# Experts' loop on TensorE: the second product placed directly behind the first, and tokens, bias and transposes across in one run behind it

## The chip, the cores and the metric

The program runs on one core of one Trainium2 chip. The metric is the device time of one execution in microseconds (us). TensorE (PE in the profile) multiplies, and its weight loads have a row of their own (PEld); VectorE is DVE, ScalarE ACT, GpSimd POOL; SyncE (SP) issues most of the transfers. TensorE writes its products to PSUM, in eight banks; a matmul's stationary operand is loaded into the array first, the moving operand is streamed through it.

## The reference, cut to what matters

One decoder layer on a batch of 4 sequences of 512 tokens, 256 wide: a recurrent mixer with an MLP, a causal cross attention with 16 heads, and a feed-forward layer of 48 experts. The change is in the experts alone:

```
logits = xf @ Wr.T
vals, idx = jax.lax.top_k(logits.T, cap)
w = jax.nn.softmax(vals, axis=-1)
xg = xf[idx]
h = jax.nn.gelu(jnp.einsum('ecd,esdm->ecsm', xg, W1) + b1[:, None], approximate=False)
y = jnp.einsum('ecsm,esmk->ecsk', h, W2) + b2[:, None]
y = y.reshape(E, cap, D) * w[..., None]
out = jnp.zeros_like(xf).at[idx.reshape(-1)].add(y.reshape(-1, D))
```

E is 48, cap 64. Each expert takes its 64 best tokens (256 values each), multiplies them with four 256x256 blocks of W1 (1024 hidden values for each token), adds b1, applies gelu, multiplies each 256 of the hidden values with a 256x64 block of W2, adds b2, weighs the rows and adds them to the output.

## The kernel before

Everything up to the experts (mixer, attention, router) is in front of the change and the same in both kernels. The experts come in 24 pairs. One pair's 2 x 64 tokens fill the 128 partitions. A loop goes over the pairs; on TensorE it has five steps for a pair, each a small function:

- `tokens(p)` (L1979 to L1985): two transposes of the gathered rows `xg` into PSUM bank 0. ACT copies them to `xgT` (L1561).
- `first(p)` (L1987 to L2001): the first product, eight matmuls with 512 moving columns. The two experts of the pair work side by side, each in 64 columns of the array (128 x 64 stationary); banks 1 and 2. Each matmul of f32 shows as two in the trace, so sixteen. ACT copies bank 1 (L1567), DVE bank 2 (L1290), to `HB`.
- `across(p)` (L2003 to L2012): eight transposes of `HB`, banks 3 and 4. DVE adds b1 on the way out (L1297, two halves) and ACT applies gelu in place (L1572, two halves), which gives `hb`.
- the bias: one bf16 matmul with 256 columns (L2023) that writes b2 to bank 5 or 6. Its stationary operand has six rows (6 x 128): b2 is kept in three bf16 pieces for each of two experts.
- `second(p)`: the bias and then the second product (L2029), sixteen matmuls of 64 moving columns, again 128 x 64 stationary, which add to the same bank; 32 rows in the trace. DVE weighs the result (L1308), POOL scatters it with adding transfers (L853), and gathers the rows of pair p + 6 (L835).

The names in the trace are those of the memory behind: `xg` lies in `wkv_s` or `wq_s`, `HB`, `hb`, `xgT` and the pieces of b2 in `X`, the weighed rows in `row` or `wo_s`, the weights in `ring_a` or `arena`.

The order is written out by hand on each engine; semaphores join the engines. On TensorE, step p of the loop is: `first(p + 1)`, `tokens(p + 2)`, the bias and `second(p)`, `across(p + 1)`. Six steps are unrolled in a loop that runs three times, and the last six are written out behind it. Step 22 has no tokens, and step 23 is eight matmul rows that add kept results (L2039), then the bias and `second(23)`. Then come the rest of the kept results (L2039) and sums with an identity (L2044), which close the output.

The weights of a pair are 2048 KB (W1) and 512 KB (W2). They lie in a ring of six slots and one spare for pair 23. SP refills a slot in this order: wait for the end of `first(p)`, issue W1 of p + 6 (L525), wait for the end of `second(p)`, issue W2 of p + 6 (L528) and its b2 (L651). All of these stand in one queue, so W1 of the next pair is issued behind the wait for `second(p)`.

In front of the loop stand `tokens(0)`, `first(0)`, `tokens(1)`, `across(0)`.

Of the kernel before, what the change touches and what calls it, by code (L numbers as in the profile page):

```python
# [15 lines left out]
B, T, D = 4, 512, 256  # L16
# [23 lines left out]
NP = E // 2  # L40
RING = 6
# [90 lines left out]
def build(nc, x, ctx_in, w_in, w_gate, w_out, coupling, w_mlp1, w_mlp2, w_q, w_kv, w_o, w_r,  # L132
# [7 lines left out]
    with stack:  # L140
# [6 lines left out]
        def signal(name, per, unit=1):  # L147
            return Signal(sem(name), per, unit)
# [4 lines left out]
        def bank(n, k=1):  # L153
            return PS[:, n * 512:(n + k) * 512]
# [31 lines left out]
        def carve(n):  # L186
# [38 lines left out]
              for n in range(2)]  # L225
# [57 lines left out]
        pair_of = yr[0:2 * NPC, 2432:2496].bitcast(BF16)  # L283
# [4 lines left out]
        b2_s = [x_flat[0:2 * NPC, 2048 + n * D:2048 + n * D + D // 2].bitcast(BF16)  # L288
                for n in range(RING)]
# [109 lines left out]
        b_ring = [signal(f"b_ring{n}", 1, 16) for n in range(RING)]  # L399
# [17 lines left out]
        yws = signal("yws", 2)  # L417
# [71 lines left out]
        early = [(name, 0, k) for name in ("query_in", "key") for k in range(KT)]  # L489
        middle = [("split_k", 0, 0), ("query", 0, 0), ("query", 0, 1), ("split_q", 0, 0)]  # L490
        late = [(name, 0, k) for *_, name, k, ahead in IN_TIME if name == "value" and ahead > 0]
        finish = [(name, B - 1, k) for *_, name, k, ahead in IN_TIME if ahead < 0]

        halves = (slice(0, NK), slice(NK, P)), (slice(NK, P), slice(0, NK))
# [1115 lines left out]
        def _(pe):  # L1610
# [368 lines left out]
            def tokens(p, u, r):  # L1979
                pe.wait_ge(gathered[u], 16 * (r + 1))  # L1980
                pe.wait_ge(xge.s, xge.before(p, 1))
                for k in range(KT):
                    mm = pe.transpose(bank(0)[:, k * P:(k + 1) * P],
                                      xg[u][:, k * P:(k + 1) * P], ident[:])
                mm.then_inc(xgt.s, 1)  # L1985

            def first(p, u, r):  # L1987


                pe.wait_ge(xge.s, xge.now(p, 1))  # L1990
                pe.wait_ge(w1_ring[u].s, w1_ring[u].now(r, 1))
                for n in range(2):

                    pe.wait_ge((hea, hed)[n].s, (hea, hed)[n].before(p, 1))
                    for k in range(KT):
                        for e in range(2):
                            mm = pe.matmul(bank(1 + n)[CAP * e:CAP * (e + 1), :],  # L1997
                                           xgT[:, k, CAP * e:CAP * (e + 1)],
                                           w1_of[u][:, e, k, n * 512:(n + 1) * 512],
                                           start=(k == 0), stop=(k == KT - 1))  # L2000
                    mm.then_inc(h1m.s, 1)  # L2001

            def across(p):  # L2003

                for a in range(2):
                    pe.wait_ge((hea, hed)[a].s, (hea, hed)[a].now(p, 1))
                    pe.wait_ge(hbs.s, hbs.before(p, a + 1))
                    for c in range(4):
                        n = 4 * a + c
                        mm = pe.transpose(bank(3 + a)[:, c * P:(c + 1) * P],  # L2010
                                          HB[:, n * P:(n + 1) * P], ident[:])
                    mm.then_inc(htm.s, 1)  # L2012

            def second(p, u, r, weights=None):


                pe.wait_ge(b_ring[u].s, b_ring[u].now(r, 1))
                y = bank(5 + u % 2)
                v, filling = weights or (u, r)
                pe.wait_ge(w2_ring[v].s, w2_ring[v].now(filling, 1))  # L2020
                pe.wait_ge(gel.s, gel.now(p, 2))
                pe.wait_ge(yws.s, p + 1)
                pe.matmul(y[:, 0:D], pair_of, b2_s[u], start=True, stop=False,  # L2023
                          skip_group_check=True)
                for sl in range(S):
                    for m in range(M2 // P):
                        c = sl * (M2 // P) + m
                        for e in range(2):
                            mm = pe.matmul(y[CAP * e:CAP * (e + 1), sl * KO:(sl + 1) * KO],  # L2029
                                           hb[:, c * P + CAP * e:c * P + CAP * (e + 1)],  # L2030
                                           w2_of[v][:, e, sl, m, :], start=False,
                                           stop=(m == M2 // P - 1), skip_group_check=True)
                mm.then_inc(y2m.s, 1)

            def kept_part(p, tile):

                b, t = tile // TT, tile % TT
                opens = p == NP - KEPT and t % 2 == 0
                return pe.matmul(final_sum(b, t), chosen[p - NP + KEPT][:, tile, :], ye[p % RING],  # L2039
                                 start=opens, stop=(tile < TT and p == NP - 1), skip_group_check=True)  # L2040
# [8 lines left out]
            tokens(0, 0, 0)  # L2049
            first(0, 0, 0)  # L2050
            tokens(1, 1, 0)
            across(0)
            with pe.Fori(0, NP // RING - 1) as r:
                for u in range(RING):
                    p = r * RING + u
                    v = (u + 1) % RING
                    first(p + 1, v, r + (u + 1) // RING)
                    tokens(p + 2, (u + 2) % RING, r + (u + 2) // RING)
                    second(p, u, r)
                    across(p + 1)  # L2060
            r = NP // RING - 1
            for u in range(RING):
                p = NP - RING + u
                if p + 1 < NP:
                    first(p + 1, *((u + 1, r) if p + 1 < NP - 1 else (RING, 0)))
                if p + 2 < NP:
                    tokens(p + 2, (u + 2) % RING, r + (u + 2) // RING)
                if p == NP - 1:
                    pe.wait_ge(yws.s, NP - KEPT + 3)
                    pe.wait_ge(hot, 2)  # L2070
                    for tile in range(TT):
                        kept_part(NP - KEPT, tile)
                second(p, u, r, (RING, 0) if p == NP - 1 else None)
                if p + 1 < NP:
                    across(p + 1)

            for tile in range(TT, B * TT):
# [67 lines left out]
```

## Time and profile before

| what | value |
|---|---|
| median of 3 runs | 666.74 us (664.8 to 667.35) |
| the profiled execution | 666.3 us, its span 664.6 us |
| TensorE busy in the span | 577.7 us (87%) |
| experts' loop, 482 to 625 us | TensorE busy 142.66 of 143.00 us, granted clock 1.00 |
| weight transfers, 504 to 618 us | 396 GB/s |
| indirect transfers of POOL (gathers and scatters) | 6.03 MB |

The span is the time from the first to the last instruction; 1.7 us of the execution lie around it. The profile was taken of one execution, and times within it are counted from the span's start. A start-to-start distance on TensorE tells more than the duration of a row, since matmuls overlap each other. DMA share is the mean busy share of the 16 DMA engines.

### The profile page before, as it was taken

To read this page: it belongs to the slowest core of one execution; us is meant where nothing else is said; L and a number is where in the kernel's file an instruction comes from. 1 tells how busy PE (TensorE), PEld (TensorE's weight loads), DVE (VectorE), ACT (ScalarE), POOL (GpSimd) and SP (SyncE) were. 2 spreads that over 40 slices of the span, in tenths; PEclk is the share of its full clock that TensorE was granted. 3 is DMA by queue.
4 is the path that set the end of the run, shared out by engine and by line. 5 is a ranking of instruction groups with operands and counts; after the bars stand their busy time and mean duration, and the time that the engine had idled before them with its cause. 6 is when DMAs were issued, how large, how long until landed. Compare 5 with 4: busy or idle time off the path is not lost.

```text
span 664.6 us, 11020 instructions
## 1 busy us (share of the span) xinstructions
PE 577.7 (87%) x3848; PEld 334.2 (50%) x3848; DVE 383.4 (58%) x802; ACT 274.8 (41%) x455; POOL 188.4 (28%) x232
## 2 busy tenths in 40 slices
PE   6699999999979879999999978860499999999994
PEld 3457667574844445555455544330145545545581
DVE  5884654443266767795687768059733334334655
ACT  3142341514126666666767656510043233333304
POOL 2152213142232112222212223110233454452233
PEclk9799999999999899999999999995599999999998
DMA  8796000010640362066114651039179999999873
GB/s 264 230 375 217 2 0 0 0 64 15 211 127 1 119 170 61 1 195 176 44 48 140 216 232 64 1 119 418 61 243 376 394 394 391 404 395 393 279 277 126
DMA packets 43583, 120.38 MB, mean 181 GB/s; under 512 B 6212, under 2 KB 28308, under 8 KB 40468
## 3 DMA queue, kind: packets, MB, share of 16 engines
q1 hardware_dynamic: 38372, 113.20, 47.0%
q0 software_dynamic: 4320, 6.03, 4.1%
q10 hardware_dynamic: 848, 0.60, 0.3%
q8 instruction: 24, 0.39, 0.3%
q14 instruction: 19, 0.16, 0.1%
HBM read 95.88 MB, written 21.83 MB: 177 GB/s over the span
## 4 chain that ended last, share of the span: by engine, by line
PE 75%; DVE 12%; ACT 7%; issue 3%; POOL 1%; DMA 1%; DVEq 0%; ACTq 0%; POOLq 0%; SPq 0%
PE PS L1997 13%; PE PS L1668 8%; PE PS L1677 8%; PE PS L1833 5%; PE PS L1753 4%; PE PS L1820 4%; PE PS L1794 4%; PE PS L2029 4%; PE PS L2010 4%; DVE Mx L1123 3%; PE PS L1772 2%; ACT arena L1488 2%; PE PS L2039 2%; PE PS L1790 2%; PE PS L1745 2%
## 5 line engine op out<-in xcount | busy, mean ns | idle before, releaser
L1123 DVE TENSOR_REDUCE Mx<-PS 128x1 f32<-128x384 f32 (+3 forms) x176 | 103.6, 634 | 39.1 <-PE PS L1794 38.1
L1500 ACT ACTIVATE arena<-PS 128x512 f32<-128x512 f32 (+1 forms) x176 | 90.3, 559 | 48.2 <-PE PS L1820 46.7
L795 POOL TENSOR_SCALAR_AFFINE_SELECT arena<-arena 128x512 f32<-128x512 f32 x64 | 40.9, 639 | 164.3 <-ACT arena L1500 164.3
L1820 PE MATMUL PS<-arena 108*128 108x512 bf16 (+3 forms) x256 | 61.7, 303 | 13.2 <-ACT arena L1500 5.9
L1794 PE MATMUL PS<-arena 96*128 96x128 bf16 (+3 forms) x256 | 62.6, 302 | 0.0
L1668 PE MATMUL PS<-arena 128*128 128x512 f32 x128 | 56.1, 594 | 3.2 <-ACT arena L1410 1.6
L1677 PE MATMUL PS<-arena 128*128 128x256 f32 x256 | 55.9, 379 | 0.0
L1617 PE MATMUL PS<-ident,identb 128*128 128x512 bf16 x82 | 25.0, 453 | 33.2 <-DVE Y L1248 29.3
L1290 DVE COPY X<-PS 128x512 f32<-128x512 f32 x24 | 16.6, 691 | 62.2 <-PE PS L1997 62.2
L1677 PEld LDWEIGHTS PS<-arena 128*128 128x128 f32 x256 | 48.6, 190 | 6.5
L1572 ACT ACTIVATE X<-X 128x512 f32<-128x512 f32 x48 | 29.4, 630 | 52.5 <-DVE X L1297 52.5
L1833 PE MATMUL PS<-arena 128*32 128x128 f32 (+3 forms) x512 | 47.1, 441 | 1.0 <-POOL arena L795 1.0
L1790 PE MATMUL PS<-causal,identb 128*128 128x128 bf16 (+2 forms) x176 | 43.9, 249 | 3.9 <-DVE Mx L1123 1.8
L1488 ACT ACTIVATE arena<-PS 12x1024 bf16<-12x1024 bf16 x32 | 30.8, 1009 | 38.8 <-PE PS L1804 38.7
L1997 PE MATMUL PS<-ring_a,X 128*64 128x512 f32 x192 | 43.8, 599 | 0.5 <-ACT X L1561 0.5
L1997 PE MATMUL PS<-arena,X 128*64 128x512 f32 x192 | 43.9, 599 | 0.0
L1820 PEld LDWEIGHTS PS<-arena 108*128 108x128 bf16 x256 | 21.5, 97 | 41.6 <-issue 13.5
L1668 PEld LDWEIGHTS PS<-arena 128*128 128x128 f32 x128 | 24.2, 190 | 32.4 <-issue 31.8
L1410 ACT ACTIVATE arena<-PS,vec 128x512 f32<-128x512 f32 x16 | 11.4, 775 | 62.9 <-PE PS L1626 62.9
L1297 DVE TENSOR_TENSOR X<-PS,Y 128x512 f32<-128x512 f32 x48 | 31.0, 686 | 10.5 <-PE PS L2010 9.3
L853 POOL DMA_INDIRECT sums<-row x14 | 22.3, 1593 | 47.5 <-DVE row L1308 47.5
L715 POOL TENSOR_SCALAR ve<-mv 128x4 f32<-128x4 f32 x16 | 3.9, 244 | 100.4 <-DVE mv L922 91.6
(212 smaller groups left out, 971.6 us busy)
## 6 DMA issues: line engine op xcount, KB each, us to landing
ring_a<-experts SPq DMA_DIRECT2D x12, 2048.0 KB, 15.6
arena<-experts SPq DMA_DIRECT2D x12, 2048.0 KB, 16.8
arena<-pieces SPq DMA_DIRECT2D x192, 64.0 KB, 2.3
ring_a<-experts SPq DMA_DIRECT2D x12, 512.0 KB, 14.8
sums<-zrow SPq DMA_DIRECT2D x3, 2048.0 KB, 20.3
arena<-experts SPq DMA_DIRECT2D x12, 512.0 KB, 16.1
pieces<-arena SPq DMA_DIRECT2D x4, 768.0 KB, 4.1
pieces<-ring_a SPq DMA_DIRECT2D x4, 768.0 KB, 3.7
```

The source lines that it names most:

```text
L795: pool.affine_select(out=pb[j % 2][:, :, 0:P], in_=pb[j % 2][:, :, 0:P], compare_op=ALU.is_ge, fill=0.0, base=0, pattern=[[0, GH], [1, P]] ...
L1123: dve.tensor_reduce(Mx[:, g % 2, i, heads[0]:heads[-1] + 1], bank(score_banks[(g * NSH + u) % 3])[:, 0:len(heads) * w] .rearrange("p (h n) ...
L1297: dve.tensor_tensor(hb[:, a * 512:(a + 1) * 512].rearrange("p (c n) -> p c n", c=8), bank(3 + a).rearrange("p (c n) -> p c n", c=8), b1_s[ ...
L1488: act.activation(QTs[SK:SX, GH * g + 2 * m:GH * g + 2 * m + 2, :], wide(spare(0).bitcast(BF16)[SK:SX, 0:T], 2), ACT.Copy)\
L1500: act.activation(pb[j % 2][:, heads[0]:heads[-1] + 1, 0:w], bank(exp_banks[(g * NSH + n) % 2])[:, 0:len(heads) * w] .rearrange("p (h n) -> ...
L1668: mm = pe.matmul(bank(HIDDEN[m % 4]), wm1_s[:, k, m * P:(m + 1) * P], xT2[:, k, :], start=(k == 0), stop=(k == KT - 1))
L1677: mm = pe.matmul(PS[:, 6 * 512 + t * D:6 * 512 + (t + 1) * D], hid[:, m, t * P:(t + 1) * P], wm2_s[:, m, :], start=(m == 0), stop=(m == MT ...
L1790: pe.matmul(o[:, 0:len(heads) * w].rearrange("p (h n) -> p h n", h=len(heads)) [:, :, i * P:w], identb[:], wide(causal[:], len(heads)), st ...
L1794: mm = pe.matmul(o[:, a * w:(a + 1) * w], QTs[0:SK, g * GH + h, i * P:(i + 1) * P], KTs[0:SK, g * GH + h, 0:w], start=False, stop=True, sk ...
L1820: mm = pe.matmul(bank(exp_banks[(g * NSH + n) % 2])[:, a * w:(a + 1) * w], KTs[0:SX, g * GH + h, j * P:(j + 1) * P], QTs[0:SX, g * GH + h, ...
L1833: mm = pe.matmul(bank(6)[VW * h:VW * (h + 1), j * P:T], Vb[:, j, g * GH + h, :], pb[j % 2][:, h, 0:T - j * P], start=(j == 0), stop=(j == ...
L1997: mm = pe.matmul(bank(1 + n)[CAP * e:CAP * (e + 1), :], xgT[:, k, CAP * e:CAP * (e + 1)], w1_of[u][:, e, k, n * 512:(n + 1) * 512], start= ...
```

## The change

`second` loses its bias, which becomes a function of its own, `second_bias`. Step p of the loop becomes: `first(p + 1)`, `second(p)`, `tokens(p + 2)`, `second_bias(p + 1)`, `across(p + 1)`. So the bias is written for the next pair, a step ahead, and `second_bias(0)` is added in front of the loop. DVE, ACT, POOL and SP are unchanged.

```diff
+            def second_bias(p, u, r):
+
+                pe.wait_ge(b_ring[u].s, b_ring[u].now(r, 1))
+                pe.wait_ge(yws.s, p + 1)
+                pe.matmul(bank(5 + u % 2)[:, 0:D], pair_of, b2_s[u], start=True, stop=False,
+                          skip_group_check=True)
+
             def second(p, u, r, weights=None):
 
-
-                pe.wait_ge(b_ring[u].s, b_ring[u].now(r, 1))
                 y = bank(5 + u % 2)
                 v, filling = weights or (u, r)
                 pe.wait_ge(w2_ring[v].s, w2_ring[v].now(filling, 1))
                 pe.wait_ge(gel.s, gel.now(p, 2))
-                pe.wait_ge(yws.s, p + 1)
-                pe.matmul(y[:, 0:D], pair_of, b2_s[u], start=True, stop=False,
-                          skip_group_check=True)
...
             tokens(1, 1, 0)
+            second_bias(0, 0, 0)
             across(0)
...
                     first(p + 1, v, r + (u + 1) // RING)
+                    second(p, u, r)
                     tokens(p + 2, (u + 2) % RING, r + (u + 2) // RING)
-                    second(p, u, r)
+                    second_bias(p + 1, v, r + (u + 1) // RING)
                     across(p + 1)
...
-                if p + 2 < NP:
-                    tokens(p + 2, (u + 2) % RING, r + (u + 2) // RING)
                 if p == NP - 1:
...
                 second(p, u, r, (RING, 0) if p == NP - 1 else None)
+                if p + 2 < NP:
+                    tokens(p + 2, (u + 2) % RING, r + (u + 2) // RING)
                 if p + 1 < NP:
+                    second_bias(p + 1, u + 1, r)
                     across(p + 1)
```

How the instructions stand on TensorE, first in the middle of the loop (L1997 is `first`, L1983 `tokens`, L2023 or L2018 the bias, L2029 or L2031 the second product, L2010 `across`; REGISTER_ALU and ISA rows prepare a wait):

```order
 L1997 MATMUL PS<-arena,X 64x512 x8
+L2026 REGISTER_ALU
+L2031 MATMUL PS<-ring_a,X 64x64 x16
 L1983 MATMUL PS<-ident,wq_s 128x128 x2
-L2021 REGISTER_ALU
-L2023 MATMUL PS<-X,Y 128x256
-L2029 MATMUL PS<-ring_a,X 64x64 x16
+L2018 MATMUL PS<-X,Y 128x256
 L2007 ISA
 L2010 MATMUL PS<-ident,X 128x128 x4
```

The second product has moved up past the tokens to stand behind the first; the bias stays between tokens and `across`, with what was the second product gone from behind it.

At the end of the loop on TensorE, steps 22 and 23, before:

```order
L1997 MATMUL PS<-arena,X 64x512 x8
L2023 MATMUL PS<-X,Y 128x256
L2029 MATMUL PS<-arena,X 64x64 x16
L2010 MATMUL PS<-ident,X 128x128 x8
L2039 MATMUL PS<-row,ring_a 128x256 x4
L2023 MATMUL PS<-X,Y 128x256
L2029 MATMUL PS<-arena,X 64x64 x16
L2039 MATMUL PS<-row,ring_a 128x256 x28
```

and after (L2041 is what was L2039):

```order
L1997 MATMUL PS<-arena,X 64x512 x8
L2031 MATMUL PS<-arena,X 64x64 x16
L2018 MATMUL PS<-X,Y 128x256
L2010 MATMUL PS<-ident,X 128x128 x8
L2041 MATMUL PS<-row,ring_a 128x256 x4
L2031 MATMUL PS<-arena,X 64x64 x16
L2041 MATMUL PS<-row,ring_a 128x256 x28
```

The bias of pair 23 has left the place between the kept results and the last second product, and stands in front of the last `across`.

## Rows read from the trace of the kernel before

**Rows 1.** Chain of waits, one loop step: start us, us, what.

```profile
606.53 3.58 PE PS L1997 x16
610.11 0.37 PE PS L1983 x2
610.48 0.21 PE PS L2023
610.69 1.08 PE PS L2029 x32
611.78 1.02 PE PS L2010 x8
```

**Rows 2.** Timeline of TensorE, last and first matmuls of a step's parts: start, us, what.

```profile
559.39 0.59 PE L1997 MATMUL PS<-ring_a,X 128*64 128x512 f32 x1
559.91 0.33 PE L1983 MATMUL PS<-ident,wkv_s 128*128 128x128 f32 x1
...
560.08 0.27 PE L1983 MATMUL PS<-ident,wkv_s 128*128 128x128 f32 x1
560.28 0.28 PE L2023 MATMUL PS<-X,Y 6*128 6x256 bf16 x1
560.49 1.15 PE L2029 MATMUL PS<-arena,X 128*64 128x64 f32 x32
...
561.42 0.22 PE L2029 MATMUL PS<-arena,X 128*64 128x64 f32 x1
561.57 0.33 PE L2010 MATMUL PS<-ident,X 128*128 128x128 f32 x1
```

**Rows 3.** Timeline of TensorE in front of the loop: tokens(1), then across(0).

```profile
485.78 0.44 PE L1983 MATMUL PS<-ident,wkv_s 128*128 128x128 f32 x2
486.05 0.60 PE L2010 MATMUL PS<-ident,X 128*128 128x128 f32 x4
486.81 0.66 PE L2010 MATMUL PS<-ident,X 128*128 128x128 f32 x4 [0.15 <-DVE X L1290]
```

**Rows 4.** Timeline of weight loads within a first product.

```profile
558.53 0.14 PEld L1997 LDWEIGHTS PS<-ring_a,X 128*64 128x64 f32 x2 [0.28 <-issue]
558.96 0.14 PEld L1997 LDWEIGHTS PS<-ring_a,X 128*64 128x64 f32 x2 [0.28 <-issue]
```

**Rows 5.** Stretches: us, busy PE, PEld, DVE, ACT, POOL; PEclk, DMA share, GB/s.

```profile
492.00:494.00 2.00, 2.00 (x36) 1.62 (x32) 0.67 (x2) 0.00 (x0) 0.00 (x0) 1.00 0.46 137
504.00:618.00 114.00, 114.00 (x1096) 59.01 (x1095) 45.70 (x75) 40.16 (x73) 47.86 (x53) 1.00 1.04 396
```

**Rows 6.** The last W1 transfer (pair 22): issue, time to landing; TensorE at first(22).

```profile
L525 SPq DMA_DIRECT2D arena<-experts x1: 328/328/328, 587.5 to 587.5; - x1
DMA to landing us min/median/max: 29.2/29.2/29.2
...
618.99 3.65 PE L1997 MATMUL PS<-arena,X 128*64 128x512 f32 x16
```

**Rows 7.** Timeline of SP at the first refills: W2 of pair 6, W1 of pair 7.

```profile
492.89 0.33 SPq L528 DMA_DIRECT2D ring_a<-experts  x1
...
494.05 0.33 SPq L525 DMA_DIRECT2D ring_a<-experts  x1
```

**Rows 8.** Timelines of ACT and TensorE: gelu, copies of tokens, a product that waited.

```profile
556.85 1.23 ACT L1572 ACTIVATE X<-X 128x512 f32<-128x512 f32 x2 [2.26 <-DVE X L1297]
...
560.47 0.38 ACT L1561 ACTIVATE X<-PS 128x256 f32<-128x256 f32 x1 [1.48 <-PE PS L1983]
...
481.75 0.38 ACT L1561 ACTIVATE X<-PS 128x256 f32<-128x256 f32 x1 [4.45 <-PE PS L1983]
482.19 3.66 PE L1997 MATMUL PS<-ring_a,X 128*64 128x512 f32 x16 [0.47 <-ACT X L1561]
```

**Rows 9.** Behind the loop, timelines of DVE and TensorE: the last additions and sums.

```profile
648.32 1.23 DVE L1360 TENSOR_TENSOR X<-X,Y 128x1024 f32<-128x1024 f32 x1 [1.01 <-DMA X<-sums]
...
649.94 5.31 PE L2044 MATMUL PS<-X,ident 128*128 128x512 f32 x12
```

## The prediction

> **What bounds the kernel now.** I read the share of busy time by stretch first, then the chain of waits, then the timeline of TensorE at single boundaries, and last the transfers. From 504 to 618 us TensorE has no idle time at all (114.00 of 114.00 us, granted clock 1.00), and the transfers run at 396 GB/s with a DMA share of 1.04 [rows 5]. So two things are near their limit at once. The chain of waits stays on TensorE: one step is 3.58 + 0.37 + 0.21 + 1.08 + 1.02 = 6.26 us, without a wait between its five parts [rows 1]. What can be gained is therefore only in how TensorE's own instructions follow each other.
>
> The timeline shows that they don't follow at one pace. Within the first product, weights for the next matmul pair are loaded every 0.43 us [rows 4], so that is the pitch of a pair. The last pair starts at 559.39 and the first transpose behind it at 559.91: 0.52 us [rows 2]. Transposes go at 0.11 us: two steps from 485.78 to 486.05 are 0.27 us [rows 3], of which the first takes 0.17 (559.91 to 560.08) [rows 2]. From the second token transpose to the bias it is 0.20 instead of 0.11; from the last pair of the second product to the first transpose across 0.15 (561.42 to 561.57), where a pair's pitch is 0.06 (0.93 us for 15 steps from 560.49) [rows 2]; from the last transpose to the next first product 1.02 - 0.17 - 6 x 0.11 = 0.19 instead of 0.11 [rows 1 to 3]. So each change of part costs about 0.09 us ahead of it and about 0.05 behind it, in the first step of the new part. What changes each time is the array's shape in the row: 128*64, 128*128, 6*128, 128*64, 128*128. Where the shape stays, nothing is lost: tokens(1) and across(0) stand next to each other in front of the loop, and the step between them is at the pitch [rows 3].
>
> **The change part by part.** Call the parts F (first), T (tokens), B (bias), S (second), A (across).
>
> Before, a step has five boundaries: A|F, F|T, T|B, B|S, S|A. After, F and S stand together, both 128*64 and both f32, and the boundaries are A|F, S|T, T|B, B|A: four. Three of the four have a price in the rows: A|F and T|B are the same as before, S|T is like S|A (the same two shapes). B|A is in no row; the nearest is B|S, 0.21 us from bias to the next part, of which the bias itself takes a share that the rows don't divide; I take the same 0.21 and the usual 0.05 behind it. Could it be free? T|B is the same pair of shapes the other way round and costs 0.09, so I don't take that, but its end is another 0.15 us a step. F|S is not in the rows either. Its ends are nothing (the second product's first weights load during F's last pair, as F's own do) and 0.14 (they don't). I take nothing, by rows 4: the loads lie 0.43 us apart, take 0.14 each, and the matmuls keep the pitch of 0.43. So a step saves one boundary, 0.09 + 0.05, about **0.15 us** with rounding, and becomes 6.11 us.
>
> What else moves. S(p) now stands 0.37 + 0.21 = 0.58 us earlier in its step, so the wait for gelu(p) comes 0.58 us earlier, ahead of everything else of the step; gelu(p) ends at 558.08 [rows 8], and F(p + 1) of that step goes on to 559.91 [rows 2], so F hides it. T(p + 2) comes 1.0 us later, and ACT's copy of it with it, with F(p + 2) waiting for that copy: see the third rival. The wait of B(p + 1) for the weighed rows of pair p - 1 is a whole step old. Its wait for b2(p + 1) stands five steps behind the issue; that transfer is queued right behind W2(p + 1), which S(p + 1) needs two parts later anyway, and W1(p + 1), ahead of both in the queue, has let F(p + 1) go some 4.9 us before (F, S and T lie between). DVE weighs S(p) earlier, between its copy of bank 2 and the bias of b1, where it was idle. SP's wait for S(p) ends 0.58 us earlier, and so does every scatter on POOL.
>
> In front of the loop B(0) is added, 0.21 us and a boundary. A(0) waits there for DVE's copy until 486.81 anyway [rows 3], and B(0) fits ahead of that wait: nothing.
>
> **The sum, and the transfer that cuts it.** There are 21 steps from first(1) to first(22): 21 x 0.15 = 3.15 us, so F(22) would start at 618.99 - 3.15 = 615.84. But its weights are issued at 587.5 and land 29.2 us later, at 616.7 [rows 6]: before, that was 2.3 us of slack; now it is a wait. Would the landing move up too? Between 504 and 618 us the engines are full, so an earlier issue there buys nothing. But at 492 to 494 us they are nearly empty (137 GB/s, share 0.46) [rows 5], since SP holds W1(7) back, behind W2(6), until S(0) is done (issues at 492.89 and 494.05) [rows 7]. S(0) ends 0.58 us earlier, so W1(7) and all that is queued behind it can be up to 0.58 us earlier. Against it, TensorE's lead brings gathers and scatters forward that share the engines: 3 us of lead are half a step, with two transfers of 0.13 MB each (6.03 MB for 46 of them), half of it 0.13 MB or 0.3 us at 396 GB/s. The landing thus moves between 0 and 0.58 us; I take 0.3. F(22) starts at 616.4 instead of 618.99: **2.6 us** are left of 3.15 (2.3 to 2.85).
>
> Behind that: the step from F(22) to F(23) saves 0.15, the one from F(23) to A(23) 0.15. At the last second product the bias stood between the wait for gelu(23) and the product, for 0.21 us [rows 1]; it is now ahead of A(23), and 0.2 go. Sum 2.6 + 0.15 + 0.15 + 0.2 = 3.1 us. The rest of the chain is kept results and sums on TensorE. The last sums need the outputs that DVE adds; its last addition ends at 649.55, and TensorE, starting its last twelve rows at 649.94, needs it only after eight of them, 8 x 0.43 = 3.4 us on [rows 4, 9]: 3.8 us of margin, against at most 3.65 that TensorE gains. The last scatters also start earlier, so this doesn't become the bound, though only just.
>
> The profiled execution is 666.3 us (span 664.6), 0.4 below the median of 666.74 and within its runs. 666.3 - 3.1 = **663.2 us**.
>
> **The rivals.**
>
> First, the transfers don't cut: they run a little faster without a profile, or land earlier than I allow. Then all 3.15 + 0.5 = 3.65 us stay: 662.6 us. For it: the cut is only half a microsecond in 114 us of full transfers, 0.5%. Against: rows 6 and the full stretch in rows 5. The other way, a landing later by 1 us gives 664.2.
>
> Second, the boundary doesn't go: F|S costs as much as any other, and time stays at 666.3. The Trainium skill has a rule to that effect, in "TensorE: Matmul & The Clock Gate", section "The mechanism": weight loads overlap with running matmuls only where the row groups differ, and here F and S both use all 128 rows. By that rule the second product's first load would wait for F's last pair. This trace doesn't agree: 0.14 us of load for each pair lie within a pitch of 0.43 [rows 4], on the same 128 rows. As a mechanism from rows: F|S at 0.14 us takes back all 0.15 of a step, 22 times.
>
> Third, slower: F(p + 2) begins to wait for ACT's copy of the tokens. Before, 2.5 us lie from the second token transpose (560.08) to the next first product; after it is 0.20 + 0.21 + 1.02 = 1.43. ACT starts its copy 0.39 us behind that transpose and takes 0.38 (560.47) [rows 2, 8], and a first product that did wait started 0.06 us after such a copy (481.75 + 0.38 to 482.19) [rows 8]: 0.83 needed of 1.43. Each 0.1 us that the copy came later than 0.6 us over its present delay would cost 22 x 0.1 = 2.2 us; at 0.75 the gain is gone, at 0.9 the kernel is 3.3 us slower, 669.6. For it: ACT works in order, and the copy now stands nearer to its user. Against: ACT is idle for 1.48 us before it [rows 8].
>
> **How the numbers follow.** Half a per cent is 3.3 us, about what a measurement can tell from no change here. Forecast (the transfers cut, 662.9 to 663.5): 0.50, and since 3.1 us lie just inside half a per cent, I count 0.12 of it as faster and 0.38 as same. Transfers that don't cut, 662.6: 0.27, faster. A later landing, 664 to 665: 0.09, same. No boundary gone, 666.3: 0.08, same. Slower by the copy or by something not seen: 0.06. Faster 0.39, same 0.55, slower 0.06. For the range: below, 662.6 less what the runs shown spread around their median, 661.9; above, a late landing, 665.3; some 0.17 are left out, with the second and third rival.
>
> **What would show it.** In the profile of the changed kernel: a step of 6.11 us; no gap between L1997 and the second product, whose first weight load should lie in the last pair of the first; 0.15 us from the second product to the tokens; about 0.2 from the bias to the transposes. First(22) idle with a transfer of the weights as its releaser, and the slack of W1 falling by 0.15 us a step more than before. It is wrong if the step is 6.26 (no boundary gone), if it is under 6.0 (B|A free), if TensorE waits for ACT's copy in each step, or if the end waits for DVE's additions.

## The result and the profile after

The changed kernel takes 663.65 us (median of 15 runs, 661.33 to 666.84) beside 666.7 us for the kernel before: ratio 0.9966, 95% interval 0.995 to 0.9983. This ratio is not the quotient of the two medians, which is 0.9954 and lies within the interval. The forecast was 663.2 us. The profiled execution took 662.9 us, its span 661.2 us. It is 3.4 us shorter than that of before, but 0.81 of these lie ahead of first(0) (482.19 to 481.38), in front of the change.

The chain of waits of the kernel after shows one step of the loop; the columns are start us, us, what (L2031 is the second product, L2018 the bias; compare [rows 1]):

```profile
584.52 3.58 PE PS L1997 x16
588.10 0.93 PE PS L2031 x32
589.03 0.37 PE PS L1983 x2
589.40 0.21 PE PS L2018
589.61 1.02 PE PS L2010 x8
```

In this view, which cuts a part where the one before it ends, the second product alone is shorter, 0.93 instead of 1.08 us, and the sum is 6.11 instead of 6.26. By starts in TensorE's timeline the gain lies on both sides of the boundary that is gone:

```profile
584.45 3.65 PE L1997 MATMUL PS<-arena,X 128*64 128x512 f32 x16
587.93 1.10 PE L2031 MATMUL PS<-arena,X 128*64 128x64 f32 x32
588.96 0.44 PE L1983 MATMUL PS<-ident,wkv_s 128*128 128x128 f32 x2
```

The second product starts 3.48 us after the first, where the tokens started 3.58 after it (556.33 to 559.91), and the part behind it starts 1.03 us after its own start instead of 1.08 (560.49 to 561.57 in [rows 2]): 0.10 us ahead of the boundary and 0.05 behind it. The weight loads of the same place show the difference:

```profile
587.50 0.14 PEld L2031 LDWEIGHTS PS<-arena,X 128*64 128x64 f32 x2 [0.29 <-issue]
587.93 0.78 PEld L2031 LDWEIGHTS PS<-arena,X 128*64 128x64 f32 x24 [0.29 <-issue]
...
589.33 0.09 PEld L2018 LDWEIGHTS PS<-X,Y 6*128 6x128 bf16 x1 [0.17 <-issue]
589.54 0.85 PEld L2010 LDWEIGHTS PS<-ident,X 128*128 128x128 f32 x8
```

The second product's first weights are loaded at 587.50, 0.43 us ahead of its first matmul, while the last pair of the first product runs, as the first product's own were [rows 4]. Where the shape changes, the first load of a part has the start of the part's first matmul and is not ahead of it: 588.96 for the tokens, 589.33 for the bias, 589.54 for `across`. What holds the load back there, no run shows.

The feed, by the transfer of W1 for pair 22 and the start of first(22) in the timeline, which answer to [rows 6]:

```profile
L525 SPq DMA_DIRECT2D arena<-experts x1: 327/327/327, 583.7 to 583.7; - x1
DMA to landing us min/median/max: 31.4/31.4/31.4
...
615.23 0.65 PE L1997 MATMUL PS<-arena,X 128*64 128x512 f32 x2
```

It lands at 615.1 and the product starts at 615.23: what was 2.3 us of slack is now a short wait, and the step before first(22) is 6.32 us.

Behind the loop the chain of waits has left TensorE. Of the kernel before, the chain from the last sums on:

```profile
646.67 5.16 PE PS L2044 x12
...
651.86 1.42 DVE row L1366 x4
653.28 0.29 DVE row L1369 x4
...
653.64 0.23 POOL row L883
```

and of the kernel after, from the scatter of pair 18 on:

```profile
602.60 10.95 DMA sums<-wo_s,row
...
614.39 7.28 DMA sums<-wo_s,row
...
622.46 4.77 DMA sums<-row
...
628.02 3.85 DMA sums<-row
...
635.42 9.76 DMA X<-sums
...
645.20 1.23 DVE X L1360
646.43 1.31 DVE row L1366 x4
...
648.19 0.25 POOL row L883
...
650.26 0.24 POOL row L883
```

Before, the second batch's statistics on DVE (651.86) came after TensorE's sums, and POOL, done with the first batch, stood idle for them:

```profile
653.64 0.23 POOL L883 TENSOR_SCALAR row<-row 128x4 f32<-128x4 f32 x1 [0.35 <-DVE row L1369]
```

After, four adding scatters follow one another, each issued some 0.8 us after the landing of the one before; the load of the sums waits for the last (631.9), DVE's last addition for the load, the first batch's statistics for that addition, since they stand behind it on DVE, and POOL's chain of roots for the statistics.

The profiles of all kernels, with times counted from the start of first(0) in us, so that differences ahead of the experts drop out:

| kernel | step | first(22) | second(23) | end | end less second(23) |
|---|---|---|---|---|---|
| before | 6.267 | 136.80 | 151.04 | 182.37 | 31.33 |
| after | 6.117 | 133.85 | 147.61 | 179.78 | 32.17 |
| e1, tokens between | 6.267 | 136.80 | 150.58 | 183.75 | 33.17 |
| e2, bias before tokens | 5.967 | 133.24 | 147.74 | 179.80 | 32.06 |
| e3, bias in full shape | 5.866 | 133.74 | 148.10 | 180.42 | 32.32 |
| e4, W1 ahead | 6.117 | 133.65 | 147.28 | 178.59 | 31.31 |
| e5, one scatter less | 6.117 | 133.65 | 147.71 | 179.02 | 31.31 |
| e6, statistics first | 6.117 | 135.74 | 149.52 | 181.04 | 31.52 |
| e7, before, statistics first | 6.267 | 136.80 | 151.04 | 182.35 | 31.31 |
| e8, three together | 5.967 | 133.25 | 147.54 | 178.87 | 31.33 |
| e9, and b2 ahead | 5.967 | 131.03 | 146.10 | 178.06 | 31.96 |

(In e6 the first product alone took 2.1 us longer, as the last section tells, so that its three columns of times stand that much too high; the last column does not.)

From before to after, TensorE gains 3.43 us up to second(23), and 0.84 us of it is given back behind that: 2.59 us at the end.

### The profile page after: what moved, and what is told of

Its sections match the earlier page's. It is cut to its first block, busy times and chain, and to the rows that moved or that the text cites. A ratio compares the mean times of both kernels' runs of the same rounds, so it can differ in the third digit from the quotient of the medians.

```text
span 661.2 us, 11002 instructions
## 1 busy us (share of the span) xinstructions
PE 574.7 (87%) x3848; PEld 336.4 (51%) x3848; DVE 382.7 (58%) x802; ACT 274.7 (42%) x455; POOL 190.2 (29%) x232
## 4 chain that ended last, share of the span: by engine, by line
PE 66%; DVE 13%; ACT 8%; DMA 7%; issue 3%; POOL 1%; SPq 0%; ACTq 0%; POOLq 0%; DVEq 0%
PE PS L1997 11%; PE PS L1668 8%; PE PS L1677 8%; PE PS L1753 4%; PE PS L1833 4%; PE PS L1820 4%; PE PS L1794 4%; DVE Mx L1123 3%; PE PS L2010 3%; DMA sums<-wo_s,row 3%; PE PS L2031 3%; ACT arena L1488 3%; PE PS L1772 2%; PE PS L1790 2%; PE PS L1745 2%
## 5 line engine op out<-in xcount | busy, mean ns | idle before, releaser
L1997 PE MATMUL PS<-ring_a,X 128*64 128x512 f32 x192 | 43.8, 598 | 0.5 <-ACT X L1561 0.5
L1997 PE MATMUL PS<-arena,X 128*64 128x512 f32 x192 | 43.8, 598 | 0.1
L1561 ACT ACTIVATE X<-PS 128x256 f32<-128x256 f32 x24 | 9.2, 384 | 58.6 <-PE PS L1983 58.6
```

What stands on the lines that cost most here:

```text
L1997: mm = pe.matmul(bank(1 + n)[CAP * e:CAP * (e + 1), :], xgT[:, k, CAP * e:CAP * (e + 1)], w1_of[u][:, e, k, n * 512:(n + 1) * 512], start= ...
```

## The experiments

**e1: the tokens put back between the products.** Is it the boundary, or the bias with its two waits being a step ahead?

```diff
                     first(p + 1, v, r + (u + 1) // RING)
-                    second(p, u, r)
                     tokens(p + 2, (u + 2) % RING, r + (u + 2) // RING)
+                    second(p, u, r)
                     second_bias(p + 1, v, r + (u + 1) // RING)
                     across(p + 1)
...
```

The steps that are written out behind the loop are changed in the same way, here and in e2.

> The changed kernel with the tokens put back between the first and the second product; the bias stays a step ahead, in front of the transposes across. Theory 1 (each change of the array's shape costs about 0.15 us): five boundaries again (across|first, first|tokens, tokens|second, second|bias, bias|across), so a step of 6.26 us as before, and the time of before, ratio 0.998 to 1.002. Theory 2 (what saves is that the bias is a step ahead, out of the way of the second product, with its two waits): a step of 6.12 us, ratio about 0.9966 as in the changed kernel.

The step is 6.267 us and the ratio 1.0008 (0.998 to 1.0036). With the bias still a step ahead, all of the gain is gone: what saves is that first and second product touch. (The profiled execution ends 1.4 us later than that of before, counted from first(0): DVE has its last load of the sums 167.8 us behind first(0) instead of 166.1. One profile does not tell whether the order or this one execution did that, and the interval of the timed runs is too wide for it.)

**e2: the bias in front of the tokens.** This takes one more boundary away, since tokens and transposes across have one shape.

```diff
                     second(p, u, r)
-                    tokens(p + 2, (u + 2) % RING, r + (u + 2) // RING)
                     second_bias(p + 1, v, r + (u + 1) // RING)
+                    tokens(p + 2, (u + 2) % RING, r + (u + 2) // RING)
                     across(p + 1)
...
```

> The changed kernel with the bias right behind the second product, so that tokens and transposes across, which have one shape, stand together. Theory 1 (boundaries): three are left (across|first, second|bias, bias|tokens), a step of 6.12 - 0.15 = 5.96 us. Theory 2 (bias ahead, waits): 6.12 us. On the end: if the weight transfers cap the loop, first(22) still can't start before its weights land, some 133.8 us after first(0) starts, waits some 3 us there, and the time is that of the changed kernel, ratio 0.994 to 0.997. If they don't cap it, 21 x 0.155 = 3.3 us more are gained, ratio 0.9915.

The chain of waits in this kernel:

```profile
540.22 3.58 PE PS L1997 x16
543.80 0.93 PE PS L2031 x32
544.73 0.21 PE PS L2018
544.94 0.37 PE PS L1983 x2
545.31 0.87 PE PS L2010 x8
```

The step is 5.967 us: `across` has lost the 0.15 us (0.87 for 1.02). But the loop gains little, as the timeline of TensorE tells at the last first products:

```profile
600.42 3.65 PE L1997 MATMUL PS<-ring_a,X 128*64 128x512 f32 x16 [0.54 <-issue]
607.81 3.65 PE L1997 MATMUL PS<-arena,X 128*64 128x512 f32 x16 [1.35 <-issue]
614.39 0.65 PE L1997 MATMUL PS<-arena,X 128*64 128x512 f32 x2 [0.54 <-issue]
```

Three times TensorE stands still until W1 has landed, 2.4 us in all (each product starts 0.09 us after its landing). first(22) comes at 133.24, 0.6 us earlier than in the changed kernel where 3.2 were saved in the steps. The ratio is 0.9953 (0.9929 to 0.9978), which cannot be told from the changed kernel's 0.9966. The feed is the cap, as forecast.

**e3: the bias with a stationary operand of 128 rows.** The changed kernel's order, but a bias of the array's full shape; the kernel leaves b2 out and adds an identity in its place.

```diff
-                pe.matmul(bank(5 + u % 2)[:, 0:D], pair_of, b2_s[u], start=True, stop=False,
-                          skip_group_check=True)
+                pe.matmul(bank(5 + u % 2)[:, 0:D].rearrange("p (a n) -> p a n", a=2), identb[:],
+                          identb[:].unsqueeze(1).to_broadcast([P, 2, P]), start=True, stop=False,
+                          skip_group_check=True)
```

> The order of the changed kernel, but the bias matmul has a stationary operand of 128 rows instead of 6 (an identity times an identity, bf16, the same 256 columns): b2 is left out and an identity added in its place. Theory 1: tokens, bias and across have one shape, two boundaries are left (across|first, second|tokens), and a step takes 6.12 - 0.09 - 0.15 = 5.87 us. If the type (bf16 between f32) or the kind (transpose, product) opened the gap, the step stays at 6.12. The time is capped by the weight transfers as in the changed kernel, within 1 us of it.

One step in the timeline of TensorE:

```profile
550.15 3.65 PE L1997 MATMUL PS<-ring_a,X 128*64 128x512 f32 x16
553.64 1.10 PE L2032 MATMUL PS<-arena,X 128*64 128x64 f32 x32
554.67 0.44 PE L1983 MATMUL PS<-ident,wkv_s 128*128 128x128 f32 x2
554.95 0.27 PE L2018 MATMUL PS<-identb 128*128 128x256 bf16 x1
555.06 1.04 PE L2010 MATMUL PS<-ident,X 128*128 128x128 f32 x8
```

The bias follows the tokens after 0.28 us (0.37 before) and across follows the bias after 0.11 (0.21), and the step is 5.87 us as expected. The loads of these two parts now stand 0.11 us ahead of their matmuls (554.84 and 554.95, by the same timeline's weight loads). The bias is still bf16 between f32, and a product between transposes: neither opens a gap, only the six rows did. Here, too, the last first products wait for W1, four of them and 5.1 us in all; first(22) comes at 133.74.

**e4: W1 issued ahead.** SP no longer holds W1 of the next pair behind the wait for a second product.

```diff
-            def refill(r, ring):
-                for u in ring:
-
-                    sp.wait_ge(h1m.s, h1m.now((r - 1) * RING + u, 2))
-                    weights(u, r * RING + u, second=False)
-                    sp.wait_ge(y2m.s, y2m.now((r - 1) * RING + u, 1))
-                    weights(u, r * RING + u, first=False)
...
+            def late(p):
+                u = p % RING
+                sp.wait_ge(y2m.s, y2m.now(p - RING, 1))
+                weights(u, p, first=False)
...
+            for p in range(RING, NP - 1):
+                sp.wait_ge(h1m.s, h1m.now(p - RING, 2))
+                weights(p % RING, p, second=False)
+                if p > RING:
+                    late(p - 1)
+            late(NP - 2)
```

Left out are the transfers of b2 (behind the second weights in both) and the old loop's calls.

> The changed kernel; SP issues the first weights of pair p + 6 as soon as first(p) is done, and the second weights of pair p + 5 behind that, so that the first are no longer held back behind the wait for a second product. The first weights of pair 7 are issued at about 490 instead of 492.5 us; all later landings come up to 2.4 us earlier. If the cap is the feed, the 0.2 us wait at first(22) goes, its slack is about 2 us, and the step stays at 6.12 us. If the end is set by TensorE's sums, the time falls by about 0.2 us; if it is set by the chain of the last scatters and DVE behind it, it falls by what that chain gains from emptier transfer queues at 600 to 625 us, 0 to 1 us; ratio 0.994 to 0.9965.

The last W1 in this kernel, and first(22) in the timeline:

```profile
L525 SPq DMA_DIRECT2D arena<-experts x1: 328/328/328, 581.5 to 581.5; - x1
DMA to landing us min/median/max: 30.7/30.7/30.7
...
614.47 0.65 PE L1997 MATMUL PS<-arena,X 128*64 128x512 f32 x2
```

Landing at 612.2, 2.3 us ahead of its use; every step is 6.117. The stall is gone, which gives 0.2 us at first(22), and what hangs on the scatters is there earlier too (DVE has its last load of the sums 162.6 us behind first(0) instead of 163.8): TensorE's sums are the bound again (31.31 behind second(23)), and the end gains 1.19 us in the profile. The ratio is 0.9951 (0.9923 to 0.9978); the difference to the changed kernel lies within the intervals.

**e5 and e6: what gives back 0.84 us at the end.** e5 leaves out the scatter of pair 18, so that its rows are not added; e6 exchanges two steps on DVE.

```diff
 # e5
-            sp.wait_ge(scattered[0], 16 * (NP - KEPT - APART // 2))
+            sp.wait_ge(scattered[0], 16 * (NP - KEPT - 1 - APART // 2))
...
                 home, ahead = chain(p)
+                ahead -= p > APART
...
-                scatter(p, p % RING)
+                if p != APART:
+                    scatter(p, p % RING)
...
 # e6
             four(2)
-            four(3)
             dve.wait_ge(fsum, 2)
             spread(0, lambda t: X[:, t, :])
+            four(3)
```

> The changed kernel with the scatter of pair 18 left out (its rows are not added), so that the chain of the last scatters has three links of its own instead of four and ends some 4 us earlier; nothing else moves. Theory 1 (the end waits for the scatters: their landing lets SP load the sums, DVE adds the last of them and only then takes the statistics of the first batch, on which POOL's four roots in a row hang): the loads start right behind the last weighing, 1.0 us earlier than in the changed kernel, and the end comes about 0.85 us earlier counted from first(0); from there on TensorE's sums are the bound again. Theory 2 (TensorE's sums set the end): no change at the end, under 0.2 us.

> The changed kernel; on DVE the statistics of the first batch stand in front of the addition for the last batch, which waits for a load. Theory 1 (the end waits for the load by way of DVE's order): the first statistics start about 2 us earlier, POOL's second root chain 0.85 us earlier, and the end comes about 0.85 us earlier counted from first(0), ratio to before about 0.9955. Theory 2 (TensorE's sums set the end): no change, ratio 0.9966.

In e5, DVE waits for TensorE in front of the second batch's statistics again, by its timeline:

```profile
645.73 1.40 DVE L1368 BATCH_NORM_STATS2 row<-X 128x6 f32<-128x256 f32 x4
647.04 0.36 DVE L1371 BATCH_NORM_AGGREGATE row<-row 128x2 f32<-128x6 f32 x4
648.05 1.42 DVE L1368 BATCH_NORM_STATS2 row<-PS 128x6 f32<-128x256 f32 x4 [0.65 <-PE PS L2048]
```

The end comes 31.31 us behind second(23), 0.86 less than after. In e6 it is 31.52, 0.65 less where 0.85 were expected. The timelines of DVE and of POOL show where the other 0.2 us went:

```profile
650.70 1.19 DVE L1360 TENSOR_TENSOR X<-X,Y 128x1024 f32<-128x1024 f32 x1
651.85 1.42 DVE L1366 BATCH_NORM_STATS2 row<-PS 128x6 f32<-128x256 f32 x4
...
650.95 1.04 POOL L883 TENSOR_SCALAR row<-row 128x4 f32<-128x4 f32 x1 [4.23 <-DVE row L1369]
653.82 0.23 POOL L883 TENSOR_SCALAR row<-row 128x4 f32<-128x4 f32 x1
```

The exchange puts the last addition between the two statistics. The second statistics are not late for it: they start 18.62 us behind second(23), as before the change (651.86 less 633.23 there). But POOL's first step for the first batch, which now runs beside that addition, takes 1.04 us instead of 0.24 (648.19 in the changed kernel). So POOL ends the first batch at 653.74, just after the second statistics (653.56), and begins the second one 20.59 us behind second(23) instead of 20.41. e7, e8 and e9, which have the exchange, show the same 1.03 us; that the two engines hinder each other there is an inference, which no run tests.

The ratio of e6, 0.9955 (0.9934 to 0.9976), is what was expected, but its interval is too wide to tell 0.1% apart. What e5 and e6 show rests on the traces, one execution each. e1, whose loop is as long as that of before, ended 33.17 us behind second(23), so the landing of the last load moves by more than 0.84 us between these kernels; the path is shown, its size is that of these executions.

**e7: the same exchange in the kernel before.**

> The kernel before with the same exchange on DVE. There TensorE's sums came last, DVE waited 0.72 us for them in front of the second batch's statistics, so by theory 1 the end does not move (under 0.2 us counted from first(0)), since the statistics of the first batch were not what came last. If the exchange were worth 0.85 us by itself, whatever the loop does, it shows here too.

31.31 us behind second(23), 31.33 without it: no change. So the exchange is worth something only once the loop is shorter.

**e8: three edits together**, those of e2, e4 and e6.

> Three edits on the changed kernel together: the bias in front of the tokens (three boundaries, a step of 5.97 us), W1 issued ahead of the second weights (landings some 2.2 us earlier), and the statistics of the first batch first. If the feed was the cap of the second kernel of the first set, first(22) now waits about 0.9 us in all instead of 4.6 and starts some 2.3 us earlier counted from first(0) than in the changed kernel. The end then hangs on the chain of the last scatters, which gains 1 to 3 us: 661.0 to 662.5 us where before takes 666.5, ratio 0.991 to 0.994. If the feed was not the cap, it stays at the 0.995 of that kernel.

The ratio is 0.9933 (0.9907 to 0.996), but first(22) comes at 133.25 and not 2.3 us earlier. The table of waits names a new one (line waited for: us in total, times, longest):

```profile
PE PS L2018 <- DMA X<-b_rows: 2.5, 3, 1.6
```

The bias waits for b2. In e4's order b2 of a pair is queued behind the W1 of the pair after it, and the bias, which stands a step ahead since the change, needs b2 before the first product of that later pair. At a step of 6.117 this did no harm; at 5.967 it is the bound.

**e9: b2 ahead of W1 as well.** The slot of b2 is free as soon as the next first product is done, since the bias that read it stands ahead of that.

```diff
 # beside e8
-            for p in range(RING, NP - 1):
+            for p in range(RING, NP):
                 sp.wait_ge(h1m.s, h1m.now(p - RING, 2))
-                weights(p % RING, p, second=False)
                 if p > RING:
-                    late(p - 1)
-            late(NP - 2)
+                    bias_in(p - 1)
+                if p < NP - 1:
+                    weights(p % RING, p, second=False)
+                if p > RING:
+                    sp.wait_ge(y2m.s, y2m.now(p - 1 - RING, 1))
+                    weights((p - 1) % RING, p - 1, first=False)
```

`bias_in` issues b2 alone.

> The three edits together as before, and SP issues b2 of pair p + 5 as soon as first(p) is done, ahead of the first weights of pair p + 6, instead of behind them and behind second(p - 1); its slot is free then, since the bias that reads it stands ahead of first(p) on TensorE. Theory 1 (in the three together the bias waited for b2, which lay behind the W1 of a later pair in the queue: 2.5 us in three waits): these waits go, first(22) starts at its own landing, about 131.9 us after first(0) instead of 133.25, and the end comes 0.5 to 1.3 us earlier, ratio 0.9905 to 0.9925. Theory 2 (the waits for b2 only stand where waits for W1 would stand): first(22) stays at 133.2 and the ratio at 0.9933.

659.24 us beside 665.7, ratio 0.992 (0.989 to 0.9951): faster than the kernel before. It was not timed beside the changed kernel, whose own interval (0.995 to 0.9983) it just touches. first(22) comes at 131.03, 2.2 us earlier, and what waits there are W1 (0.5 us) and a last one in front of the last first product (table of waits):

```profile
PE PS L2011 <- DVE X L1291: 1.4, 1, 1.4
```

There DVE stands in an addition that waits for a load (`join(0)`) before it copies bank 2. The same cost 0.13 us in the changed kernel (6.25 us from first(22) to first(23) instead of 6.12). Behind second(23) the end takes 31.96 us, 0.65 more than in e8: with TensorE 1.4 us earlier, its chain of waits leads through the scatters again.

## Why the prediction was right, point by point

- **The step.** 6.11 us forecast, 6.117 measured. F|S costs nothing (the load lies in the last pair), S|T 0.15 as S|A had, T|B as before, and B|A, which no row showed, 0.21 and 0.05: what was taken from B|S. By starts, the boundary that went gave 0.10 us ahead of it and 0.05 behind, where 0.09 and 0.05 were taken. e1, e2 and e3 hold five, three and two boundaries, and 6.267, 5.967 and 5.866 us: each boundary is worth 0.15 us, and the one in front of the bias 0.10, since nothing is seen behind it (e3 takes away that one and B|A, 0.25 in all).
- **The second rival**, F|S as dear as any other boundary, is out: the step is 6.117 and not 6.26 us. The Trainium skill's rule that stood beside it ("TensorE: Matmul & The Clock Gate", "The mechanism": loads overlap only where the row groups differ) does not agree with this trace, where the load at 587.50 runs beside a matmul on the same 128 rows.
- **The cap by W1.** Right in kind: first(22) starts 0.09 us after its landing, and e2 and e3 run into the same wall. The size was off: the landing moved by 0.79 us (from 134.55 to 133.76 behind first(0)) where 0.3 was taken and 0.58 set as the end. The term that was mis-sized is the earlier issue of W1(7): it came 0.73 us earlier (494.05 less 482.19 before, 492.51 less 481.38 after), since the wait for second(0) ends earlier by the 0.58 us and by the boundary that is gone, 0.15. So first(22) gained 2.95 us, not 2.6. The counter-term, gathers and scatters that come forward, is not seen.
- **Last steps of the loop.** 0.5 us forecast, 0.48 measured from first(22) to second(23), but partly by luck: from first(22) to first(23) 0.02 us were saved and not 0.15, since TensorE waited 0.13 there for DVE's copy (see e9), and from first(23) to second(23) 0.46 and not 0.35. From the start of the first kept results to the last second product 0.30 us went (2.16 to 1.86) where 0.2 were taken for the bias: a change of shape went with it.
- **The end.** Wrong: "this doesn't become the bound, though only just"; the sign of being wrong that was named for it, "if the end waits for DVE's additions", did come. The margin of 3.8 us was that of TensorE's last sums over DVE's last addition. What hangs on that addition first is not TensorE but DVE itself: the first batch's statistics stand behind it, and POOL's roots behind those. The cover by that way was what POOL stood idle between the two batches, 0.35 us before; its steps that wait for nothing follow each other after 0.07, so 0.28 us, and not 3.8. The addition itself ended only 2.31 us earlier than before, counted from first(0) (167.36 to 165.05), where TensorE had gained 3.43 up to second(23): 1.12 us, less the cover of 0.28, are the 0.84 that were given back. e5 takes them away again and e6 0.65 of them; e7 shows that before there was nothing to take.
- **The third rival** did not come. The copy of the tokens ends at 589.90 in the changed kernel and first(p + 2) starts at 590.56; in e2 the tokens stand nearer still to the product (1.24 us from start to start, 556.80 to 558.04, instead of 1.60, 588.96 to 590.56), and TensorE doesn't wait for the copy.
- **The sum.** 3.1 us forecast, 2.59 in the profile, 2.3 by the ratio (1.1 to 3.3 by its interval): 0.35 too little at the cap and 0.84 too much at the end nearly cancel, which is luck. The mechanism of the step and of the cap was right, that of the end was not. "Within half a per cent" was the likeliest case, and so it came.

## What to carry to other kernels

On TensorE count the places where the array's shape changes between neighbours, in columns or in rows, and put parts of one shape together: each such place cost 0.15 us here (0.10 in front of the single matmul of the bias), while a change of type, or from product to transpose, cost nothing. Before believing a gain in a loop, take the slack of its feed at the last step and its loss at each step; a loop whose step is 2.4% shorter used up 2.3 us of slack within 21 steps, although the feed moved up by 0.79. And follow every engine's order behind the loop: an engine in order passes a late load on to work that doesn't need it, which shows only once the loop is shorter.

## What the runs showed of the hardware that was not expected

A stationary operand of six rows counted as another array shape: 0.37 us from tokens to bias and 0.21 on to the transposes, against 0.28 and 0.11 with 128 rows (e3). The adding scatter of one pair took 10.95 us to land while the weight transfers filled the queues, and 3.85 us at the end with nothing of the weights in flight. A step of POOL on four columns took 1.04 us beside DVE's addition and 0.24 otherwise (e6). And in e6's execution the first product of the loop ran at a granted clock of 0.50, 1.2 GHz, from 483.7 to 487.4 us, where the changed kernel's profile shows 1.00; TensorE had been at 0.52 and partly idle in the 2.7 us before it. That cost 2.1 us (its first product took 5.73 us instead of 3.65), and is about as much as the whole change moves; how many of the timed runs have it is not shown, but where they do, it blurs the ratios above.
